# Moving the output's store and the load of x among the mask loads on the sync engine's queue

### Which function is being tuned?

```python
h = relu(layernorm(x))
e_k = leaky_relu(einsum('bid,bjd->bij', h * a_k, h), 0.2)      # k = 0..3
scores = where(adj == k + 1, e_k, -9e15)
x = x + softmax(scores) @ h
h = relu(layernorm(x))
hw = einsum('bnd,hde->bhne', h, W)
w = leaky_relu(sum_t (adj == t) * (e_src[t][:, None] + e_dst[t][None, :]), 0.01)
dst = softmax(where(adj == 0, -1e9, w)) @ hw + bias
o = relu(dst) + hw
x = x + layernorm_per_head(o) * gamma + beta
```

### What was edited?

In a pass, the sync engine issued mask block 0, x, blocks 1 to 4, the store, blocks 5 to 7. Now it issues blocks 0 to 2, the store, x, blocks 3 to 7. Waits, sizes and buffers stay as they are.

```diff
             def one_pass(g, p, do0, do1, do2, more):
                 for j in range(R):
-                    if j == 1 and more:
-                        load_x(g + 1, 1 - p)
-                    if j == 5 and do2:
+                    if j == 3 and do2:
                         need(sp, S["out_ready"], g - 1)
                         sp.dma_start(out[g - 2, :, :].rearrange("(r p) d -> p r d", p=P), y[:]).then_inc(S["out_stored"], 16)
+                    if j == 3 and more:
+                        load_x(g + 1, 1 - p)
                     if more:
 
                         need(sp, S["off_ready"], (g + 1) * R + j)
```

### What does the profiler show before the change?

How to read it: one execution, slowest core, us unless ns; L and a number is a source line. 1 busy time by engine, 2 the same in 40 slices (tenths; PEclk the granted TensorE clock), 3 DMA queues, 4 the chain that set the end, 5 groups by cost and what they waited for, 6 DMA issues and landing times.

```text
span 2349.3 us, 27609 instructions
## 1 busy us (share of the span) xinstructions
PE 2023.2 (86%) x9613; PEld 1217.4 (52%) x9613; DVE 1749.8 (74%) x3346; ACT 988.0 (42%) x1265; POOL 367.7 (16%) x290
## 2 busy tenths in 40 slices
PE   4799979979799797988979799797997979989984
PEld 3656545545455454554645455454554545546531
DVE  2559768876788776777877688776887777778885
ACT  2654534534345353443525335353453434535220
POOL 2101102021120211201121011210202112011011
PEclk9899989989899898998989999898998989989997
DMA  4103020020201202012030200302002020110000
GB/s 130 55 9 90 1 81 28 27 81 2 81 27 37 72 1 90 19 48 61 1 98 10 81 28 4 105 1 81 28 27 81 1 86 23 45 54 7 12 19 19
DMA packets 168788, 102.89 MB, mean 44 GB/s; under 512 B 4799, under 2 KB 168642, under 8 KB 168642
## 3 DMA queue, kind: packets, MB, share of 16 engines
q1 hardware_dynamic: 168576, 100.94, 14.2%
q10 hardware_dynamic: 66, 0.01, 0.0%
HBM read 84.17 MB, written 16.78 MB: 43 GB/s over the span
## 4 chain that ended last, share of the span: by engine, by line
issue 39%; DVE 25%; PE 23%; DMA 6%; POOL 4%; ACT 2%; SPq 0%; DVEq 0%; POOLq 0%; ACTq 0%
DVE f_qs L1153 9%; PE f_n_ps L813 8%; PE f_e_ps L721 7%; PE f_n_ps L776 4%; DMA out<-f_y 3%; POOL f_off L1364 3%; DMA f_adj<-in_adj 2%; PE f_om_ps L755 2%; DVE f_hst L1173 2%; DVE f_y L1166 2%; DVE f_y L1170 2%; DVE f_stats L1050 1%; DVE f_ahT_pT_lo L1059 1%; DVE f_hT_hs_lo L1058 1%; DVE f_ahT_pT_hi L1090 1%
## 5 line engine op out<-in xcount | busy, mean ns | idle before, releaser
L813 PE MATMUL f_n_ps<-f_qs,f_hb 128*65 128x512 f32 x2048 | 949.1, 605 | 26.3 <-DVE f_qs L1153 21.4
L1153 DVE SCALAR_TENSOR_TENSOR f_qs<-f_ub,f_V,f_mT 128x1024 f32<-128x1024 f32 x512 | 668.8, 1323 | 9.5 <-PE f_n_ps L813 7.2
L813 PEld LDWEIGHTS f_n_ps<-f_qs,f_hb 128*65 128x65 f32 x2048 | 272.9, 140 | 500.4 <-issue 444.9
L755 PE MATMUL f_om_ps<-f_hT_hs_hi,f_ahT_pT_hi 128*128 128x258 f32 x1024 | 179.5, 322 | 196.1 <-DVE f_ahT_pT_hi L1090 188.9
L755 PEld LDWEIGHTS f_om_ps<-f_hT_hs_hi,f_ahT_pT_hi 128*128 128x128 f32 x1024 | 146.4, 206 | 239.0 <-DVE f_ahT_pT_hi L1090 195.4
L919 ACT ACTIVATE f_T<-f_e_ps 128x1024 f32<-128x1024 f32 x128 | 131.1, 1024 | 277.2 <-PE f_e_ps L727 277.2
L1065 DVE CUSTOM_DVE_ANT_0 f_T<-f_e_ps,f_T 128x1024 f32<-128x1024 f32 x128 | 156.3, 1221 | 114.3 <-issue 61.9
L721 PE MATMUL f_e_ps<-f_hT_hs_hi,f_ahT_pT_hi 128*128 128x512 f32 x512 | 236.2, 461 | 4.8 <-DVE f_ahT_pT_lo L1059 4.8
L936 ACT ACTIVATE f_ahT_pT_hi<-f_T,f_small 128x1024 fp32r<-128x1024 f32 x64 | 73.3, 1146 | 333.9 <-PE f_om_ps L755 296.4
L721 PE MATMUL f_e_ps<-f_hT_hs_lo,f_ahT_pT_hi 128*128 128x512 f32 x512 | 201.7, 394 | 0.0
L721 PE MATMUL f_e_ps<-f_hT_hs_hi,f_ahT_pT_lo 128*128 128x512 f32 x512 | 201.6, 394 | 0.0
(11 more groups left out here) (142 smaller groups left out, 2666.6 us busy)
## 6 DMA issues: line engine op xcount, KB each, us to landing
f_adj<-in_adj SPq DMA_DIRECT2D x120, 512.0 KB, 3.9
f_xs<-in_x SPq DMA_DIRECT2D x16, 1024.0 KB, 5.7
out<-f_y SPq DMA_DIRECT2D x16, 1024.0 KB, 6.3
f_qs<-in_adj SPq DMA_DIRECT2D x8, 512.0 KB, 6.0
wa<-in_L_gnn_W SPq DMA_DIRECT2D x4, 64.0 KB, 2.2
aT<-in_L_gnn_a SPq DMA_DIRECT2D x4, 1.0 KB, 2.2
attn_rows<-in_L_gnn_a_src ACTq DMA_DIRECT2D x1, 5.0 KB
attn_rows<-in_L_gnn_a_dst ACTq DMA_DIRECT2D x1, 5.0 KB
```

The costliest lines, as they stand in the source:

```text
L755: last = pe.matmul(o_ps[i % 2][:, 0:width], pT[i % 2][a][:, j, :], hs[b][:, j, 0:width], start=(a == 0 and b == 0 and j == 0), stop=(a == ...
L813: last = pe.matmul(n_ps[0:E + 1, half_, :], hb[:, j, h, :], qs[u % Q_RING][:, half_ * 512:(half_ + 1) * 512], start=(j == 0), stop=(j == R ...
L1153: dve.scalar_tensor_tensor(qs[u % Q_RING][:], ub[h], V[:, j, h:h + 1], mT[p][:, j, :], ALU.max, ALU.mult)\
```

### How fast was the old version?

| what | value |
|---|---|
| profiled execution's own time | 2351.4 us |
| its span | 2349.3 us |
| TensorE (PE) busy | 2023.2 us, 86% |
| VectorE (DVE) busy | 1749.8 us, 74% |
| ScalarE (ACT) busy | 988.0 us, 42% |
| GpSimd (POOL) busy | 367.7 us, 16% |
| mean granted TensorE clock | 0.942 of full speed |
| mask block `f_adj`, 120 loads | 512 KB, 3.9 us to landing (median) |
| x `f_xs`, 16 loads | 1024 KB, 5.7 us to landing (median) |
| `out<-f_y`, 16 stores | 1024 KB, 6.3 us to landing (median) |

### What was predicted before the run?

Bound by VectorE's wait for the store of y behind x and four mask blocks; the gain, between TensorE's 188.9 and VectorE's 215.2 us less a little, was put at about 190 us, giving 2163 us, range 2138 to 2195.

### What happened to the run time?

New time over old: 0.9116, so faster.

The changed kernel takes 2145.78 us (median of four runs, 2140.86 to 2147.07), beside 2353.22 us of the kernel before on the same chip: a ratio of 0.9116, 95% interval 0.9099 to 0.9133, or 207.4 us less.

A forecast was written before the change was run, and what follows sets the result against it.

The forecast's parts named there:

- so I see no new wait: Behind x: five mask blocks instead of seven and a store, at 4.8 us a block, end earlier than now.
- the forecast of a whole gain: VectorE's wait for the store, 215.2 us in 13 passes, goes whole; gain about 190 us, 8%.
- 2163 us: Predicted time of the changed kernel, range 2138 to 2195; chance 0.96 for faster by over 0.2%.
- less a little where TensorE's pace, no longer interrupted, sets the steps: Unpriced deduction from the gain, between 188.9 and 215.2 us, leaving about 190 us.
- forecast 2.3: Steady pass: y is finished by an addition taking 2.27 us, and the store, waiting for y alone, is issued then.
- 6.4 was assumed: Store's time to landing in us, kept as before: issued near 1029, landed by about 1035.5.
- Neither way to end slower: Early mask blocks hold the queue past y, or later x and masks delay scores over 16.5 us; slower: chance 0.02.

### Why was the prediction right?

**The main cause.** VectorE needs the single tile y for the next graph's first head, and the store that empties it stood in the sync engine's program behind x, which waits for its own buffer, and behind four mask blocks of some 5 us each. In 13 passes VectorE stood still for it, 215.2 us in all. With only the store put ahead of x the kernel took 2188.1 us instead of 2352.2: 164 us of the change's 207 are the store's place alone. The time follows this wait nearly one to one. With x moved alone, so that the store had two blocks ahead of it, the wait was 76.9 us and the time 73.5 us above the changed kernel's; with five blocks ahead of it the wait was 282.8 us, 67.6 more than before, and the time rose by 68.1 us. It was the blocks that held the store: with the store right behind x and ahead of every later block, VectorE's wait for it was 2.2 us.

**The second part, 42 us, was seen only as the absence of harm.** The prediction said that five mask blocks behind x instead of seven end earlier, "so I see no new wait". That is right of the changed kernel, and the step is worth more than it said: with seven behind x a wait appears that it did not think of. GpSimd converts the blocks in order, and in the same order computes the inverse root of the variance of x, which VectorE needs for the next layer norm. While VectorE stood still for the store, the blocks had time to land (in one pass GpSimd then waited 12.21 us for the variance); once it no longer did, its need for the root came earlier than GpSimd's conversion of the fourth block behind x, and it waited 65.1 us in all for roots, where the kernel before has 9.2 and the changed one 7.4. Blocks 1 and 2, moved ahead of the store, take two conversions out of that queue. That GpSimd's order alone is enough for this was shown without moving a transfer: the changed kernel with the root put behind four blocks again took 2187.9 us, 42 more. The gain could not be had by GpSimd's order alone, though: the root put ahead of the third block behind x, with seven blocks still behind x, did not help (2217.8 us), since the root of the second layer's norm, behind the last block, then came late instead. So the forecast of a whole gain held thanks to a part of the change that the prediction gave no price, and in that it was lucky: with the store's place alone, 2163 us would have been 25 too low.

**The size.** The prediction took the gain to lie between TensorE's idle time, 188.9 us, and VectorE's wait, 215.2, "less a little where TensorE's pace, no longer interrupted, sets the steps", and put it at 190. Measured are 207.4, so this term was too small by 17: VectorE's wait is the better measure. With the store behind x and two, four or five mask blocks, the time above the changed kernel's was 73.5, 207.4 and 274.5 us, and the wait 76.9, 215.2 and 282.8: each time 96 or 97% of it. Two things make TensorE's figure too small. First, TensorE's idle time starts later than VectorE's, since TensorE still works off what it has (in one pass it idles 14.37 us, and VectorE 16.52). Second, its busy time held 30.4 us that went away as well, matmuls at a lower clock behind each stall. The Trainium skill (Trainium Kernel Development and Optimization, Performance Expectations) calls matmul busy time "a bad metric for how close a kernel is to roofline, because matmuls are pipelined"; this trace bears the caution out for another reason, the clock, with 30.4 us of busy time gone for the same 9613 matmuls. TensorE's pace took back little: in one pass, the stretch from the first head's write to the second's took 21.26 us before and 21.08 after.

**What was right as put.** The store leaves as soon as y is done (2.44 us after the addition starts, forecast 2.3) and lands long before the tile is wanted (4.5 us, where 6.4 was assumed; the tile is written 16.6 us after the issue). x left when its buffer was free, 9.22 us after the addition starts, where it was 9.21 before. Neither way to end slower came about. The mask blocks pulled forward did not hold the queue: in one pass they were out 35 us ahead of the store, and the sync engine waited for y ahead of all 16 stores. Nor did the later x and masks delay the next graph's scores: TensorE shows no wait for the mask, and VectorE waited for x once, 6.9 us, as it had before (7.0).

### What carries over to other kernels?

A transfer that empties a buffer another engine wants does not belong behind others that wait for their own buffers in one engine's program; the idle time of the engine that waits for it, here VectorE's and not TensorE's behind it, is what its place costs. When such a stall goes, look at the in-order engine next to it: work that was in time only because of the stall (here a root of 2 us behind four block conversions) becomes the next wait, and 42 of 207 us hung on that. Moving one item earlier in such a queue without shortening it can hand the wait to the next item (2217.8 us against 2188.1 here).

### What did the runs show of the hardware that I had not expected?

TensorE's clock fell behind each stall, and in the pass read closely this cost next to nothing. This is the kernel before there: the stall, and from the first head's write on (window, us, busy us and instructions of PE, PEld, DVE, ACT, POOL, granted clock, DMA share, GB/s):

```profile
1045.60:1062.10 16.50, 5.91 (x29) 3.43 (x28) 0.03 (x1) 3.21 (x3) 3.72 (x6) 0.76 0.51 159
1062.10:1069.00 6.90, 3.12 (x10) 2.35 (x11) 6.72 (x16) 0.99 (x1) 0.00 (x0) 0.50 0.25 75
1069.00:1076.00 7.00, 7.00 (x37) 4.17 (x36) 6.85 (x24) 1.19 (x2) 3.07 (x3) 0.84 0.00 0
```

and the stretch behind the first head's write in the changed kernel:

```profile
961.30:971.30 10.00, 10.00 (x51) 5.65 (x48) 9.82 (x33) 5.40 (x5) 3.22 (x2) 1.00 0.33 98
```

After the stall the granted clock is 0.50, the lower of its two levels (1.2 GHz); TensorE had been idle for 14.37 us ahead of it. In the 6.9 us behind each of the 13 stalls it is 0.50. In the changed kernel it is 1.00 in this stretch. Four matmuls at the same place of the pass, the first line before and the second after, show what the lower clock takes from TensorE:

```profile
1067.77 3.60 PE L813 MATMUL f_n_ps<-f_qs,f_hb 128*65 128x512 f32 x4
967.58 1.88 PE L813 MATMUL f_n_ps<-f_qs,f_hb 128*65 128x512 f32 x4
```

The Trainium skill (TensorE: Matmul & The Clock Gate, HAM oscillation — how this bites in real kernels) tells of bursts of matmuls that each start at the lower clock because a wait for a transfer lies between them; the trace agrees, with VectorE in between: VectorE waits for the transfer, and TensorE for VectorE. Yet VectorE was busy 6.72 of the 6.90 us at the lower clock, and the two writes of y that frame the stretch lie 21.26 us apart against 21.08 without a stall: there VectorE sets the pace, and the slow matmuls fit under it. It helped that TensorE had less left to do in that stretch, 82 matmuls against 113, having done 29 during VectorE's stall.
